# Splitting the wait for the rotary query weights, and moving the first keys' rotation ahead of the second keys' latents

## The diff under test

The semaphore of the rotary query weights becomes two. In SyncE's queue rope is issued between wqp1 and the two halves of wqp2. TensorE waits for wqp1 before the first pair of products, and for wqp2 before the second pair. The absorbed products keep their order of instructions. On VectorE, the first keys' half of the rotation comes ahead of the second keys' latents.

```diff
-            sp.dma_start(wqp1[:], wqp1_d).then_inc(ld["wqp"], 16)
+            sp.dma_start(wqp1[:], wqp1_d).then_inc(ld["wqp1"], 16)
+            sp.dma_start(rope_s[:], rope_d).then_inc(ld["rope"], 16)
             for g in range(2):
-                sp.dma_start(wqp2[QL2 * g:QL2 * (g + 1), :], wqp2_d[:, g * BANK:(g + 1) * BANK]).then_inc(ld["wqp"], 16)
-            sp.dma_start(rope_s[:], rope_d).then_inc(ld["rope"], 16)
+                sp.dma_start(wqp2[QL2 * g:QL2 * (g + 1), :], wqp2_d[:, g * BANK:(g + 1) * BANK]).then_inc(ld["wqp2"], 16)
...
             key_latents(0)
-            key_latents(1)
             dve.wait_ge(ld["rope"], 16)
             rotary_keys(0)
+            key_latents(1)
             rotary_keys(1)
...
-            def products(w1, w2, banks, first, width):
+            def first_products(w1, banks, first, width):
                 for odd in range(2):
                     at = odd * BANK + first
                     pe.matmul(ps[:, banks[odd], 0:width], cq_t1[:], w1[:, at:at + width], start=True, stop=False)
+
+            def second_products(w2, banks, first, width):
                 for odd in range(2):
                     rows = slice(QL2 * odd, QL2 * (odd + 1))
                     pe.matmul(ps[:, banks[odd], 0:width], cq_t2[rows, :], w2[rows, first:first + width], start=False,
...
-            pe.wait_ge(ld["wqp"], 48)
-            products(wqp1, wqp2, ROT_BANKS, 0, BANK)
+            pe.wait_ge(ld["wqp1"], 16)
+            first_products(wqp1, ROT_BANKS, 0, BANK)
+            pe.wait_ge(ld["wqp2"], 32)
+            second_products(wqp2, ROT_BANKS, 0, BANK)
```

More of the change, by code:

```diff
@@ L169, in build @@
         ps = ctx.enter_context(nc.psum_tensor("ps", [P, 8, BANK], F32))
-        ld = {n: sem("ld_" + n) for n in ("small", "mod_a", "win", "ident", "mask", "rope", "kab", "wqp", "oab", "wo0", "wo1",
+        ld = {n: sem("ld_" + n) for n in ("small", "mod_a", "win", "ident", "mask", "rope", "kab", "wqp1", "wqp2", "oab", "wo0", "wo1",
                                           "mod_ga", "mod_b", "wqn0", "wqn1", "xk_q", "xk0", "xk1")}
@@ L1015, in absorbed_products @@
                     pe.wait_ge(qabs_done, 2)
-                products(a_1, a_2, ABS_BANKS[g], 4 * KVL * g, 4 * KVL)
+                first_products(a_1, ABS_BANKS[g], 4 * KVL * g, 4 * KVL)
+                second_products(a_2, ABS_BANKS[g], 4 * KVL * g, 4 * KVL)
             turn_tokens(0)
```

## The program it belongs to

```python
q = rmsnorm(hidden_states @ wq_a.T, q_a_ln_w) @ wq_b.T      # q_nope 128, q_pe 64 for each head
ckv = hidden_states @ wkv_a.T
kv = rmsnorm(ckv[..., :KV_LORA], kv_a_ln_w)                 # latents of the keys
k_pe = ckv[..., KV_LORA:][:, None, :, :]
q_pe = apply_rope(q_pe, cos, sin)
k_pe = apply_rope(k_pe, cos, sin)
scores = (jnp.einsum('bhsc,btc->bhst', q_abs, kv) + jnp.einsum('bhsd,bxtd->bhst', q_pe, k_pe)) * SCALE
```

## The kernel as it stood

| what | value |
|---|---|
| measured, median of 3 runs | 110.0 us (109.44 to 110.69) |
| the profiled execution's own time | 109.62 us |
| its span on the slowest core (4) | 107.8 us |
| spans of the eight cores | 105.3 to 107.8 us |
| TensorE busy | 101.6 us (94% of the span) |
| VectorE, ScalarE, GpSimd busy | 73.2, 66.1, 61.1 us |
| rotary weights in the chain that ended last | 13% of the span |
| issue of wqp1, wqp2 (two), rope on core 4 | at 4.50, 5.99, 7.98 us |

### Its profile

How to read it: one execution, slowest core, us unless ns; L and a number is a source line. 1 busy time by engine, 2 the same in 40 slices (tenths; PEclk the granted TensorE clock), 3 DMA queues, 4 the chain that set the end, 5 groups by cost and what they waited for, 6 DMA issues and landing times.

```text
span 107.8 us, 2460 instructions; the slowest of 8 cores (105.3 to 107.8 us)
## 1 busy us (share of the span) xinstructions
PE 101.6 (94%) x890; PEld 85.3 (79%) x890; DVE 73.2 (68%) x218; ACT 66.1 (61%) x169; POOL 61.1 (57%) x56
## 2 busy tenths in 40 slices
PE   6999999589999999999999999999999999999890
PEld 6988789535977968786978899989879788898690
DVE  0015698779896797699889978787965575630661
ACT  3105386602598469598997979898777731421920
POOL 0000227594920099995392066759698757999940
PEclk9999999999999999999999999999999999999999
DMA  1899999999999999996100000000000000000001
GB/s 32 226 222 320 328 271 285 323 337 338 355 302 334 346 342 343 365 334 267 66 0 6 0 0 6 0 3 0 6 0 0 0 0 3 3 6 0 0 0 49
DMA packets 4316, 15.69 MB, mean 145 GB/s; under 512 B 592, under 2 KB 1360, under 8 KB 4048
## 3 DMA queue, kind: packets, MB, share of 16 engines
q1 hardware_dynamic: 4016, 15.44, 44.0%
q10 hardware_dynamic: 288, 0.10, 0.5%
HBM read 15.40 MB, written 0.13 MB: 144 GB/s over the span
## 4 chain that ended last, share of the span: by engine, by line
PE 75%; DMA 13%; SPq 6%; ACT 1%; issue 1%; DVE 0%; DVEq 0%; ACTq 0%
DMA wqp<-in_wqp 13%; PE ps L1279 11%; PE ps L1103 7%; PE ps L1176 6%; PE ps L1301 6%; PE ps L1170 5%; PE ps L1136 4%; PE ps L1121 4%; PE ps L1059 4%; PE ps L1003 3%; PE ps L1202 3%; PE ps L1146 3%; PE ps L1006 2%; PE ps L1192 2%; PE ps L1288 2%; PE ps L926 2%
## 5 line engine op out<-in xcount | busy, mean ns | idle before, releaser
L885 POOL TENSOR_TENSOR lo_first<-w_first,w_hi 128x1536 fp32r<-128x1536 f32 x4 | 13.8, 3456 | 10.6 <-ACT w_hi L423 10.6
L807 POOL TENSOR_TENSOR rstd<-var_e,half_neg 128x4 f32<-128x4 f32 (+1 forms) x3 | 2.6, 869 | 15.4 <-DVE var_e L545 15.4
L402 ACT ACTIVATE probs<-ps,neg_use 128x128 f32<-128x128 f32 x32 | 9.1, 370 | 1.1 <-DVE neg_use L662 1.0
L781 DVE TENSOR_TENSOR act_lo<-ps,act_hi 128x256 fp32r<-128x256 f32 x8 | 3.4, 424 | 8.1 <-ACT act_hi L498 7.9
L932 PE MATMUL ps<-warm_mat 128*128 128x128 f32 x38 | 7.7, 384 | 1.0 <-DVE k_tok L515 1.0
L932 PEld LDWEIGHTS ps<-warm_mat 128*128 128x128 f32 x38 | 7.4, 296 | 1.1 <-DVE k_tok L515 1.0
L1176 PE MATMUL ps<-k_tok,probs_t 128*64 128x65 f32 x192 | 7.4, 226 | 0.0
L1170 PEld LDWEIGHTS ps<-v_either,probs_t 128*128 128x128 f32 x48 | 6.4, 190 | 1.2 <-issue 0.7
L1176 PEld LDWEIGHTS ps<-k_tok,probs_t 128*64 128x64 f32 x192 | 6.2, 137 | 1.0
L1170 PE MATMUL ps<-v_either,probs_t 128*128 128x130 f32 x48 | 6.8, 277 | 0.1
L498 ACT ACTIVATE act_hi<-ps 128x256 fp32r<-128x256 f32 x8 | 3.0, 380 | 6.2 <-PE ps L1288 6.2
(11 more groups left out here) (222 smaller groups left out, 301.8 us busy)
## 6 DMA issues: line engine op xcount, KB each, us to landing
w_first<-in_w_exp SPq DMA_DIRECT2D x4, 768.0 KB, 21.7
wo<-in_wo SPq DMA_DIRECT2D x2, 1024.0 KB, 19.7
wqn<-in_wqn SPq DMA_DIRECT2D x2, 768.0 KB, 14.8
wqn<-in_w_exp SPq DMA_DIRECT2D x2, 768.0 KB, 24.6
x_tok<-in_xk SPq DMA_DIRECT2D x2, 512.0 KB, 10.1
wmod_b<-in_wmod_b SPq DMA_DIRECT2D x1, 768.0 KB, 22.2
x_t<-in_w_exp SPq DMA_DIRECT2D x1, 768.0 KB, 25.0
x_tok<-in_w_exp SPq DMA_DIRECT2D x1, 768.0 KB, 27.3
```

What stands on the lines that cost most here:

```text
L402: act.activation(probs[:, p % 2, u * P:(u + 1) * P], sx(p % 2)[:, u * P:(u + 1) * P], ACT.Exp, bias=bias[:, u:u + 1]).then_inc(exp_x, 1)
L885: return pool.tensor_tensor(w_parts[e][1][:, ks, parts], w_exp[e][:, ks, parts], w_parts[e][0][:, ks, parts].bitcast(F32), ALU.subtract)
```

## On the chip

Change in run time: -0.46%.

| | time, us | against the kernel before |
|---|---|---|
| before, 20 runs beside the changed kernel | 109.72 median | |
| changed, 20 runs | 109.14 median (108.81 to 109.85) | 0.9954, 95% interval 0.9932 to 0.9975 |

The change makes the kernel faster by 0.46%, some 0.5 us (0.0046 x 109.72).

What follows compares the result with a forecast made beforehand. Core 4 was taken as slowest, bound by late weights, then GpSimd's first keys: 107.8 to 107.0 us. Cores 1 and 3 would leave the slowest near 107.3; median 110.0 less 0.4 gives 109.6 us, range 108.9 to 110.3.

Steps and rivals of the forecast that it cites:

- The term for the other cores: Cores 1 and 3, span 107.4 us: earlier rope and VectorE's reordering were to gain 0.1 to 0.2 us.
- the term for the late core: Core 4: starting on wqp1 alone removes TensorE's 1.48 us weight wait; late first keys limit the gain to 0.8 us.
- The step that named GpSimd's rotation as the thing TensorE waited for: First keys' transposes on core 1: TensorE started at 24.20 us, having waited 0.71 us for exactly GpSimd's part.
- The step that priced the earlier query products at 0.1 us: Query products on cores 1 and 3: ready earlier, but TensorE comes only about 0.1 us after they were ready before.
- The step that took 0.1 to 0.2 us from GpSimd by an earlier rope: GpSimd on cores 1 and 3: an earlier rope takes at most some 0.1 to 0.2 us from it.
- The way to the other side: wqp2 behind rope lands over 2 us after wqp1, second keys' latents late too; 0.7 us wait gives 110.7 us.

## Looking back

### Why the prediction was right in its size and wrong in some of its terms

I had put the kernel at 109.6 us against 110.0, a ratio of 0.996. It measured 109.14 against 109.72, a ratio of 0.9954; over half of the distance between 109.6 and 109.14 us lies in the kernel before, which took 109.72 us and not 110.0 in the runs beside the change. The direction held, and so did half of the mechanism, late rotary weights on one core. The term for the other cores was too small by half or more, and the term for the late core came out right only with help that I had not counted.

**The main cause.** Two parts make the gain. VectorE's new order, with the first keys' rotation ahead of the second keys' latents, speeds up every core. The queue order with the split wait keeps late transfers from making one core slow. The size of each is plain in the stretch from TensorE's first fold of weights to its second absorbed products, behind which every core needs the same 77.8 to 78.0 us to its end. With both parts it is 10.11 to 10.23 us on all eight cores, where it was 10.56 us on most and 11.05 us on the slowest, core 4. VectorE's new order alone took it from 10.56 to 10.21 us on an ordinary core, but one core with late transfers (of rope above all) stood at 11.15. The queue order and the two semaphores alone left it at 10.56 us on all eight. The measured times agree in direction: 0.9982 of the time before with VectorE's order alone, 0.9978 with the other part alone, 0.9949 with both on the same chip. The first two intervals hold 1 and all three overlap, so the times alone do not show what each part is worth. An estimate from the stretch: 0.34 us is 0.31% of 109.72, and the rest of the 0.46% would be late cores that became ordinary ones.

**The wait for the rotary weights on core 4: the wait held, the gain needed the other part.** I said TensorE would give up its 1.48 us of waiting and meet the first keys instead, which would leave 0.8 us. The stretch on that core went from 11.05 to 10.21 us, 0.84 us less, and it now waits 0.44 us for the keys. But I had credited the 0.8 us to the weights alone. With the queue order and the two semaphores alone the stretch is 10.56 us, 0.49 us less than core 4 had. What I missed is a second wait behind the first: on core 4 the weights were so late that the query sums were ready when TensorE came to turn the queries, 0.50 us after its second keys. Without the late weights and with VectorE's old order, TensorE waits there for the sums like all others, 0.75 us after the second keys. VectorE's new order removes that wait. That the two figures meet, 0.8 and 0.84 us, is in part luck.

**The gain on the ordinary cores: too small.** I gave cores 1 and 3 some 0.1 to 0.2 us, and reasoned that GpSimd's part was the last input of the first keys and that the query products were needed only 0.1 us after they were ready. The cores saved 0.46 and 0.42 us, the typical core 0.34. Three steps were wrong:

- The step that named GpSimd's rotation as the thing TensorE waited for. The profile names it as releaser, but VectorE's part ended 0.14 us later. These are the two operations before the change on core 5, in the timeline, with the first keys' turn:

```profile
21.81 0.59 POOL L828 TENSOR_TENSOR k_tok<-probs_t 128x128 f32<-128x128 f32 x1
...
22.11 0.43 DVE L585 TENSOR_TENSOR k_tok<-probs_t 128x128 f32<-128x128 f32 x1
...
22.64 0.63 PE L1043 MATMUL ps<-ident_s,k_tok 128*128 128x128 f32 x4 [0.36 <-POOL k_tok L828]
```

  GpSimd was done at 22.40 us, VectorE at 22.54, and TensorE followed 0.10 us later. With VectorE out of the way the keys are turned 5.22 us after the first fold instead of 5.30. This is 0.08 us of the 0.34. It is no more because GpSimd's three operations took 1.82 us in the changed kernel instead of 1.72. The sign stood in my own rows: on core 1 GpSimd ended at 23.95 us and TensorE began at 24.20, a gap of 0.25 us, where it follows GpSimd by 0.05 us when GpSimd really is last.

- The step that priced the earlier query products at 0.1 us. TensorE came to the query turn and stood. Before the change on core 5, the sums of the query products (GpSimd, L820) ended at 26.90 us, and TensorE began the query turn at 27.00, 0.75 us after the second keys' turn:

```profile
26.16 0.74 POOL L820 TENSOR_TENSOR q_all<-probs 128x256 f32<-128x256 f32 x1
...
26.25 0.66 PE L1043 MATMUL ps<-ident_s,k_tok 128*128 128x128 f32 x4
27.00 1.06 PE L1071 MATMUL ps<-ident_s,q_all 128*128 128x128 f32 x8
```

  The sums were late because GpSimd had waited 1.6 us for VectorE's products. TensorE was waiting for them, where I had read the 0.1 us as slack. With the queue order and the two semaphores alone the turn still came 0.75 us after the second keys on six cores and 0.76 and 0.77 us on the others; with VectorE's new order it came 0.50 us after them. This is another 0.25 us; the small rest lies in TensorE's own instructions.

- The step that took 0.1 to 0.2 us from GpSimd by an earlier rope. On core 1 GpSimd started its rotation right at the end of its roots before the change too (22.23 us), so there was nothing to take. On core 3 it had waited 0.18 us for rope, and that was worth 0.08 us of its stretch.

**The way to the other side: it occurred and did little harm.** I feared that wqp2 behind rope would land late and hold TensorE between the two pairs of products. It did, by 0.52, 0.43 and 0.16 us on cores 1, 2 and 3. On cores 2 and 3 the first keys were not ready earlier than that; on core 1 they were, by some 0.2 us. The stretch was 10.11 to 10.22 us on these cores all the same. With the split taken out of the changed kernel, so that TensorE waited for all the weights before the first product, late weights made the stretch 0.9 us longer and more on five of eight cores. The four runs in which every core kept a mean clock of 0.99 or more gave 1.0038 (0.9982 to 1.0094) of the time before; the median of all twelve was 111.27 us, against 109.45 for the kernel before.

**What was missing: the clock.** In that kernel, a wait of 2.52 us on one core was followed by half the granted clock. Such a core shows a mean clock near 0.984 over the span. Among runs under 115 us it appears in 5 of 41 runs of the two kernels with one wait for all the weights and rope last (the one before, and the one with VectorE's order alone), in 8 of 12 of the kernel with rope ahead of wqp2 and no split, and in none of 38 of the kernels with the queue order and the split. That the late weights bring the slower clock is seen on the core with the 2.52 us; that the change takes such runs away is only what these counts suggest, and it is hardly any part of the 0.9954, which leaves most of them out.

### What to carry to other kernels

A wait on several semaphores is charged to one of them. Before trusting the name, add start and duration of every input's last operation. Here TensorE began 0.05 us after the true last input when that was GpSimd's and 0.10 us after when it was VectorE's; an input that ends so close before the waiting engine's start on every core is the one to move, and such a gap is a wait, not slack. Look also for the next wait that a late input hides: on core 4 it was worth 0.25 us. Where the slowest of eight cores is the time, compare one stretch on all cores: a change of the typical core and a change of the late core add up only if both are made. When two transfers feed two halves of one accumulation, give each its own wait if other work needs the queue between them; without it the reordering turned here into a longer stand, and on one core into a slower clock.

### What the runs showed of the hardware

- VectorE's multiplication of 128x128 from SBUF (L582) took 0.28 us beside GpSimd's small power operation (L833) and 0.54 us beside GpSimd's own multiplications, in the same kernel. In the changed kernel the first rotation takes 0.28, 0.29 and 0.29 us, where the three took 0.54, 0.28 and 0.43 us; this and the filled wait let the query products start 5.2 us after the first fold instead of 6.6. The Trainium skill, GPSIMD Engine Reference, section Specifications, says that GpSimd's SBUF interfaces are shared with VectorE, with contention for VectorE instructions with two SBUF inputs. The 0.28 and 0.54 us agree with it; L833 beside the same instruction shows no such cost. Nor does every pair: the second multiplication (L583), which began together with GpSimd's subtraction (L828), took 0.28 us.
- It goes both ways, and a later start of VectorE's rotation can win. With VectorE's order alone, VectorE waited 0.24 us for rope on cores 0 and 3. GpSimd's second multiplication (L826) then took 0.50 us instead of 0.63, its three operations together 1.63 us instead of 1.82, and the stretch was 10.02 and 10.01 us, against 10.21 to 10.24 us on the five cores where rope was in. Core 3, and core 5 of the same profile for comparison:

```profile
20.36 0.29 DVE L582 TENSOR_TENSOR probs_t<-probs_t,rope_s 128x128 f32<-128x128 f32 x1 [0.24 <-DMA rope_s<-in_rope]
21.13 0.50 POOL L826 TENSOR_TENSOR probs_t<-probs_t,rope_s 128x128 f32<-128x128 f32 x1
...
20.82 0.29 DVE L582 TENSOR_TENSOR probs_t<-probs_t,rope_s 128x128 f32<-128x128 f32 x1
21.91 0.63 POOL L826 TENSOR_TENSOR probs_t<-probs_t,rope_s 128x128 f32<-128x128 f32 x1
```

  The same is seen on core 1 of the changed kernel: VectorE began its rotation 0.18 us later after the first fold than on core 5, L826 took 0.50 us against 0.64, and the stretch was 10.11 us, the shortest of that profile. What overlaps with what decides one to two tenths of a microsecond. No run set this start on purpose, so which overlap does it is not shown.
- TensorE's granted clock fell to 0.50 after a wait of 2.52 us on one core, and stayed at 1.00 after a wait of 2.11 us on another of the same run (core 2, where the first products took 1.95 us).
